# The correlation table of a decoder layer on ScalarE's DMA queue

**Profile.** One profiled execution on the slowest core, in us unless ns is written; L12 is line 12 of the kernel. 1 busy time (PEld: TensorE's weight loads), 2 busy tenths in 40 slices (PEclk: granted clock), 3 DMA queues, 4 the chain that ended last, 5 costly groups with the idle time before them and its releaser, 6 DMA issues.

```text
span 78.0 us, 1496 instructions; the slowest of 8 cores (76.0 to 78.0 us)
## 1 busy us (share of the span) xinstructions
PE 67.9 (87%) x548; PEld 56.1 (72%) x548; DVE 42.2 (54%) x112; ACT 48.2 (62%) x121; POOL 32.2 (41%) x21
## 2 busy tenths in 40 slices
PE   3993499999999999999989999999999999999100
PEld 1372446799759999998969978787764999987000
DVE  1030079767870891345263756684217845899970
ACT  6142068591799709979997799993003597678010
POOL 6700000011007980592972954999960001970000
PEclk9999999999999999999999999999999999999995
DMA  0778999999999999962999955676100000000003
GB/s 4 261 98 212 309 326 305 300 330 349 306 337 322 356 344 329 363 246 72 279 333 292 283 168 158 172 199 194 38 0 0 0 0 0 0 0 0 0 0 135
DMA packets 4146, 14.46 MB, mean 185 GB/s; under 512 B 940, under 2 KB 1836, under 8 KB 3884
## 3 DMA queue, kind: packets, MB, share of 16 engines
q1 hardware_dynamic: 3996, 14.25, 58.9%
q10 hardware_dynamic: 144, 0.13, 0.5%
HBM read 14.05 MB, written 0.26 MB: 184 GB/s over the span
## 4 chain that ended last, share of the span: by engine, by line
PE 64%; DVE 12%; DMA 9%; ACT 8%; issue 3%; SPq 2%; DVEq 0%
PE bank L239 14%; PE bank L362 11%; DMA CT<-in_ctab 9%; PE bank L454 5%; PE bank L262 4%; PE bank L335 4%; PE bank L268 4%; PE bank L246 3%; PE bank L223 2%; PE bank L308 2%; PE bank L357 2%; PE bank L344 2%; ACT bank L607 2%; ACT WOH L589 2%; PE bank L230 2%
## 5 line engine op out<-in xcount | busy, mean ns | idle before, releaser
L690 POOL TENSOR_TENSOR WOL<-WO,WOH 128x1536 fp32r<-128x1536 f32 x4 | 13.9, 3464 | 8.5 <-ACT WOH L589 8.5
L262 PE MATMUL bank<-BUSY 128*128 128x512 bf16 x29 | 8.1, 435 | 1.2 <-DVE BUSY L746 1.2
L239 PE MATMUL bank<-XT,WQ 128*128 128x128 f32 x72 | 8.5, 275 | 0.0
L239 PEld LDWEIGHTS bank<-XT,WQ 128*128 128x128 f32 x72 | 8.3, 192 | 0.0
L512 ACT ACT_TABLE_LOAD x6 | 7.7, 1283 | 0.8 <-PEq L996 0.7
L702 POOL TENSOR_TENSOR PA<-Hb,A 128x344 f32<-128x344 f32 x3 | 3.7, 1230 | 8.2 <-DVE Hb L917 8.2
L262 PEld LDWEIGHTS bank<-BUSY 128*128 128x128 bf16 x29 | 3.0, 110 | 5.1 <-issue 1.9
L694 POOL TENSOR_TENSOR W13L<-W,WKVR 128x688 fp32r<-128x688 f32 (+1 forms) x2 | 6.3, 3158 | 0.1
L589 ACT ACTIVATE WOH<-WO 128x1536 fp32r<-128x1536 f32 x4 | 5.9, 1486 | 0.1
L670 POOL CAST B13H<-B 128x43 fp32r<-128x43 f32 x1 | 0.3, 336 | 13.6 <-DMA B<-in_b 13.6
L607 ACT ACTIVATE bank<-bank,nb 128x128 f32<-128x128 f32 x16 | 5.4, 341 | 0.6 <-DVE nb L823 0.5
(11 more groups left out here) (175 smaller groups left out, 173.9 us busy)
## 6 DMA issues: line engine op xcount, KB each, us to landing
WQ<-in_wqT SPq DMA_DIRECT2D x4, 768.0 KB, 15.2
WO<-in_woT SPq DMA_DIRECT2D x4, 768.0 KB, 22.3
W<-in_w SPq DMA_DIRECT2D x1, 1376.0 KB, 7.1
A<-in_a SPq DMA_DIRECT2D x1, 1376.0 KB, 17.6
WKV<-in_wkT SPq DMA_DIRECT2D x1, 768.0 KB, 9.3
WKV<-in_wvT SPq DMA_DIRECT2D x1, 768.0 KB, 11.2
W<-in_w2T SPq DMA_DIRECT2D x1, 768.0 KB, 9.9
IT<-in_inv SPq DMA_DIRECT2D x1, 512.0 KB, 9.8
```

The costliest lines, as they stand in the source:

```text
L239: ins = pe.matmul(dst[:, m * P:(m + 1) * P], wts[:, k, m * P:(m + 1) * P], act[:, k, :], start=i == 0, stop=i == KD - 1)
L262: pe.matmul(dst[:], BUSY[:, 0:P], BUSY[:], start=True, stop=True)
L690: pool.tensor_tensor(WOL[:, v], WO[:, v], WOH[:, v].bitcast(F32), ALU.subtract).then_inc(wo_lo, 1)
```

**Old kernel.**

| what | value |
|---|---|
| median of 3 runs | 79.75 us (79.56 to 79.94) |
| the profiled execution: its time, span of its slowest core | 79.74 us, 78.0 us |
| busy share of the span: TensorE, VectorE, ScalarE, GpSimd | 87%, 54%, 62%, 41% |
| DMA moved | 14.46 MB, mean 185 GB/s |
| the chain that ended last: TensorE, VectorE, DMA, ScalarE | 64%, 12%, 9%, 8% |

**Computes.**

```python
f = rfft(x); corr = irfft(f * conj(f))            # per row, 512 lags
weights, delay = top_k(corr, 6)
x = layernorm(x + sum(softmax(weights) * x rolled by delay))
hidden = concat([context, x])                      # keys and values of both
q, k, v = x @ Wq.T, hidden @ Wk.T, hidden @ Wv.T   # 16 heads, 4 key heads, 96 wide
x = layernorm(x + softmax(q k / sqrt(96)) v @ Wo.T)
x = layernorm(x + qlora(silu(qlora(x)) * qlora(x)))
```

**Change tried.** The load of `CT` is taken out of SyncE's list, and ScalarE issues it, after its first table load and the dummy activation that brings it on.

```diff
             load("xT", XT[:], xT)
             load("fwd0", DT[:, 0], fwd[:, 0])
             load("fwd1", DT[:, 1], fwd[:, 1])
-            load("ctab", CT[:], ctab)
             load("ctx", CTX[:], ctxT)
             load("wk", WK, wkT)
...
             act.wait_ge(eps_set, 1)
             load_table(0, ACT.Exp)
+            act.dma_start(CT[:], ctab).then_inc(loaded["ctab"], 16)
```

**Effect.** Change in run time: +1.1%.

The change makes the kernel slower: 80.46 us median (80.09 to 80.96, 6 runs) against 79.59 us (79.27 to 79.94, 6 runs), a ratio of 1.0111 with a 95% interval of 1.0068 to 1.0153. The profiled execution after took 80.96 us; its slowest core has a span of 79.2 us, against 78.0. Medians are of all executions and ratios of the fast ones alone, so that the two can differ; the profiled executions with the issue held back (85.44 us) and with the table second in SyncE's list (83.75 us) were not among the fast ones.

A forecast was written before the change was run, and what follows sets the result against it. The prediction took the start to be bound by the correlation table's load, to 8.81 us. Keys ending at 13.24 instead of 13.92 us gain 0.68, of which 0.55 was taken: 79.2 us, range 78.5 to 80.1.

The forecast's parts named there:

- That the start is bound by one load, and that a shift there reaches the end: Correlation waits for its table to 8.81 us, squared spectra ready at 6.91; time gained before 13.9 us should reach the end.
- the masked row: Row that VectorE finishes at 13.87 us before TensorE's transposes; expected ready at about 12.0 us after the change.
- The issue at 2.24 us, behind the dummy activation: ScalarE issues the correlation table after its table load and dummy activation, at 2.24 us, 0.13 us later than before.
- That the transform tables come in time while the table shares the engines with them: Correlation table no longer queues behind 512 KB but shares DMA engines; the gain counted no delay of the transform tables.
- The table at about 7 us: Correlation table expected to land at about 7 us, letting the correlation start 1.9 us earlier, at 6.91 instead of 8.81.
- The key weights as the new limit, at 12.35 us: Context keys wait for weights landing unchanged at 12.35 us, then end at 13.24 instead of 13.92: 0.68 us gained.
- TensorE's rate: TensorE's matmuls at the start: no term for a changed rate; 14 fillers counted at 3.02 us, context keys at 0.89.
- The way to a slower kernel that was named: Correlation table's small packets take turns with other loads, finishing at 9.7 us: chain 0.9 later, 80.65 us; slower chance 0.14.

**Why the prediction was wrong.**

**The main cause.** The correlation table is issued at 0.87 us, ahead of both transform tables, and takes DMA time from them. The spectra, which come first, so start at 6.09 us on the slowest core, after 1.3 us in which TensorE stood idle, and run at the lower rate, with which TensorE begins: 32 matmuls take 3.68 us. The correlation no longer waits for its own table, to 8.81 us, but for the spectra, to 9.77. The 79.59 us became 80.46, and in the profiled execution the 14 filler matmuls behind the correlation start 1.23 us later, with a span 1.2 us longer. That the early issue made the first transform table late is shown: with the issue held back to 2.26 us the spectra started at 4.71 to 4.92 us on every core. For the rate, 11 fillers in place of 8 ahead of the spectra kept TensorE busy until the late transform table came; the same spectra then took 2.29 us, and the changed kernel (81.24 us) was level with the kernel before that had the same fillers (81.33 us). The changed kernel with 8 fillers was not timed beside these two, so how much of the loss is the rate stays an estimate.

**That the start is bound by one load, and that a shift there reaches the end: right.** The correlation waited for its table on the slowest core, and the 1.23 us shift of the fillers came out as 1.2 us of span. The wait was there on four of the eight cores only: over the cores of the kernel before, the correlation starts at 6.54 to 8.85 us, and on core 3 the second transform table was already the gate (landed at 6.62, correlation at 7.85). The spare time of the transform tables was small, on the slowest core about 0.1 us (first one landed at 4.35, TensorE came to it at 4.44), and the prediction did not look at it. One reading was off without effect: the masked row is written in two halves, and 13.87 us is the end of the first; the second ended at 14.21.

**The issue at 2.24 us, behind the dummy activation: wrong.** This is the step that failed first. It was taken from the order of the program; ScalarE's queue issued the load without waiting for the engine's work ahead of it, and the trace has it at 0.87 us, during the function-table load of 0.74 to 2.02 us.

**That the transform tables come in time while the table shares the engines with them: wrong, and the step that decides.** The sum had no term for it. On the slowest core they took 4.5 to 4.8 us in place of about 3, and the spectra began 1.6 us later than the 4.49 us of the slowest core before. With the table second in SyncE's own list, without a second queue, the kernel took 82.6 us against 80.83 (ratio 1.0179), its slowest core again held up by a transform table, to 8.35 us. The place in the order of the bytes costs by itself.

**The table at about 7 us: right in direction, from a wrong issue time.** It landed 4.5 us after 0.87, at about 5.4, and was then of no use, since the squared spectra that it is multiplied with were not there.

**The key weights as the new limit, at 12.35 us: about right, and not reached.** They landed at about 12.5; TensorE came to them at 14.27.

**TensorE's rate: left out.** The clock was taken as given. Timed a second time (1.0203), the changed kernel shows a fall in the granted clock: on its slowest core TensorE, already at the higher rate, is idle from about 5.5 to 7.33 us, then has 0.50 granted, and the second spectrum takes 1.97 us where 1.09 is usual. An estimate from the chains of two executions, not timed side by side: the fillers behind the correlation start at 11.24 us with the low rate and, with 11 fillers ahead, at 9.55 with little of it, so the rate costs 1.69 us, and without it the change would have been ahead of the 10.01 of before by 0.46 us on the slowest core. The timings with 11 fillers do not show such a gain (81.24 against 81.33 us); there the kernel before started its correlation no later than 8.53 us, and 8.68 was the changed kernel's latest. Nor does the length of the pause alone decide: in the second timing three cores had pauses of 0.96 to 1.25 us ahead of the spectra and took 1.09 us for the first 16 matmuls all the same, and in the first profile three cores stood 1.0 to 1.3 us between the spectra, once at the higher rate, and kept it.

**The way to a slower kernel that was named: its time (80.65 us) came close by luck, its mechanism was not what happened.** It had the correlation table arrive late, from taking turns with other loads. As changed, that table was early and the others were late. The mechanism exists: with the issue held back to 2.26 us the spectra started in time, but the table landed as late as 10.44 us and the kernel took 84.6 us against 80.83. In the profiled execution of that kernel TensorE stood 2.48 us, its granted clock fell to 0.50, and correlation and fillers took 2.83 us longer than in the kernel before with 11 fillers.

What stays open is how the DMA engines share out their time between two queues at any moment, and so why the table's delay on the second queue, issued at 2.26 us, varies from 5.3 to 8.2 us over the cores. It also stays open why a pause of about 1 us ahead of the spectra left TensorE at the lower rate on some cores and not on others.

**What to carry to other kernels.**

When a load moves to another queue, find out when that queue really issues it, and then list every load that is in flight beside it: the one that loses may be one that the consumer needs earlier. If the loser's consumer is TensorE and it has little spare time, price the pause twice, once as the wait and once as the lower rate that may go with it, and look at all cores, since the slowest one decides. In this kernel the table's old place, right behind the tables of the spectra that must be done first, beat the three others tried: second in the same list, and on the second queue at 0.87 and at 2.26 us.

**What was not expected of the hardware.**

A load that follows an activation in ScalarE's program was issued 1.16 us before that activation began (0.87 against 2.03 us); a wait on a semaphore that the activation raises held it to 2.26 us. A load of 193.5 KB issued at 2.26 us on an otherwise idle second queue took up to 8.18 us, longer than the up to 6.70 us when it was issued at 2.11 us on the full first one. Issued at 0.87 us there, it made the input late too, which had been issued before it: landed at up to 4.9 us in place of 3.9. And on the slowest core a pause of TensorE of 1.3 us at its starting rate was followed by 32 matmuls in 3.68 us, in place of 2.29 without the pause, while the clock column showed 1.00; on other cores a pause of the same length was followed by the higher rate.
